# Feed-forward tiles of a graph layer woven into the gather turns: 17 of 49 tiles moved, the aggregate loaded a stage earlier, z made by ScalarE

## The chip, the core and the metric

One core of a Trainium2 chip runs the whole program. TensorE (PE, with its weight loads PEld), VectorE (DVE), ScalarE (ACT), GpSimd (POOL) and SyncE (SP) each take their instructions in order and wait for each other by semaphores; DMA is issued from SP, ACT and POOL. The metric is the device time of one execution in microseconds (us). The changed program has to be compared with the median of three runs of the program before.

## The reference, cut to what matters

6250 nodes of 512 features, 100000 edges (sorted by destination), one core, float32.

```python
xn = layernorm(x)
# gnn branch: out[v] = relu(xn @ self_w.T + self_b + (sum over edges v<-u of xn[u]) @ neigh_w.T + neigh_b)
agg = segment_sum(xn[col], row)
gnn = relu(xn @ self_w.T + self_b + agg @ neigh_w.T + neigh_b)
# mix branch: linear ("flow") attention over all nodes, then a feed-forward layer
y   = xn + flow_attention(layernorm(xn) * g1 + be1) @ Wo + bo
mix = y + gelu((layernorm(y) * g2 + be2) @ W1 + b1) @ W2 + b2
x = x + gnn + mix
# last: router, top 2 of 8 experts
x = x + moe(layernorm(x))
```

## The kernel before

Nodes are worked in 49 tiles of 128 rows. The program is a row of stages, each a block of its own with a barrier at its end; `stages(...)` in a block writes a software pipeline over the tiles for one engine, two turns to a loop pass, and the order of its parts is the order in that engine's queue. `Flow` and `Transfers` hold the semaphores: `after(t)` waits for step t, `freed(t)` for step t - 2. Three stages matter here.

**Front stage** (the block with `turn_q`, `attention`, `turn_u`, `first_products`, `turn_hidden`, `second_products` on PE; 1197 to 1622 us). For each tile: q is loaded and scaled (`scaled_q`), turned by PE, split into a high and a low part (ACT writes the high one, DVE `low_q` the low one, so that three fast products give a float32-like product), multiplied with the mixed weights; DVE adds xn (`y_statistics`, L1441), takes mean and variance; POOL makes the inverse root in two instructions (`root`, L1297 and L1299); DVE normalizes (`normal`, L1456), PE turns, two more products with Gelu between them, and `mixed` (L1467) writes the tile of xm. POOL also scatters the last edge records in this stage: 34 turns of four indirect DMAs (L212).

**Gather stage** (1624 to 2730 us). Edges have been sorted into edge tiles of 128 edges, each with one destination tile ("bucket"). y = xn @ neigh_w.T lies in memory (`y_d`), the self part in `self_d`. First SP loads the whole of `self_d` into `agg` (one transfer of 12544 KB, L1508). Then 119 turns of `GRP` = 7 edge tiles: POOL `gather` issues seven indirect DMAs that fetch 128 rows of y each (L1523); PE `spread` multiplies each with a one-hot matrix (float32, two passes, L1536) into one of seven PSUM banks `PA`; DVE `add` adds the bank to the destination tile's columns in `agg` (L1568), after reading the destination from a table. DVE also writes the one-hot matrices of the next turn (`hot`, L1552) and the row numbers of the turn after that (`indices`, L1558). Two buffers: POOL's turn t + 2 waits for PE's turn t and for `indices(t + 2)`, which stands behind the seven adds of turn t in DVE's queue.

**Light stage** (2731 to 2940 us), one tile after another: SP loads xm (L1608), POOL adds a bias (L1627), DVE adds it to relu(agg) (`x1_of`, L1674) and takes statistics, POOL makes the root (L1633, L1635), DVE writes z (`normal_z`, L1694), PE turns z, ACT and DVE split it (L1665, L1699), PE makes the router's logits (16 columns), and DVE copies them out (`logits_of`, L1704). SP stores x1 and z.

## Time and profile before

| | |
|---|---|
| median of 3 runs | 3543.35 us (3542.38 to 3543.37) |
| the profiled execution: its own time | 3537.01 us |
| the profiled execution: its span | 3535.3 us, mean granted TensorE clock 0.92 |
| busy | PE 2943.5 us (83%), DVE 2282.5 (65%), POOL 2226.5 (63%), ACT 589.2 (17%) |

The profile is of one execution. Busy time is what the trace shows for each engine; instructions that only issue a DMA are not counted for SP and ACT, while POOL's indirect DMAs, whose descriptors it makes itself, are. Idle time is put down to what ended it (`<-`), and "issue" is time in which the engine waited for nothing that the trace shows. No single engine is busy all the time, since each stage has its own limit, so the stages are read one by one.

### The profile page before, as it was taken

The page shows a single profiled execution, that of the slowest core. Times are in us where ns is not written, and L with a number is a line of the kernel's source. Part 1 is how long each engine was busy: PE and PEld are TensorE (multiplying, and loading weights), DVE is VectorE, ACT ScalarE, POOL GpSimd, SP SyncE. Part 2 cuts the span into 40 slices and gives each one's busy share as a digit, 9 for nine tenths or more (in the row PEclk, how much of TensorE's full clock was granted, in tenths as well). Part 3 has the DMA queues.
Part 4 walks back from the last instruction along what each step waited for, and adds up shares of the span by engine and source line. Part 5 has one row for each costly group of instructions (what it writes and reads, how often), then busy time and mean ns, then how long its engine had stood idle before and what let it go on. Part 6 is the DMA issues. An engine that isn't in the chain of part 4 may idle for free. (4 is left out here: it accounts for less than half of the span.)

```text
span 3535.3 us, 49945 instructions
## 1 busy us (share of the span) xinstructions
PE 2943.5 (83%) x11442; PEld 1804.0 (51%) x11443; DVE 2282.5 (65%) x3633; ACT 589.2 (17%) x993; POOL 2226.5 (63%) x2749
## 2 busy tenths in 40 slices
PE   5969999799788699994888888888886667399898
PEld 2448888455577477772222222222221565388687
DVE  9845555565666388883666666666665777466566
ACT  1013333111111134330000000000000111333233
POOL 0077777688888477611777777777775650266565
PEclk8979999899899799997999999999999556699999
DMA  2324444456556244445777777777777650577464
GB/s 96 128 71 151 152 153 152 161 197 225 194 202 230 67 128 131 131 137 223 204 208 208 208 208 208 208 208 208 208 208 159 209 201 27 176 262 258 147 196 147
DMA packets 283792, 617.97 MB, mean 175 GB/s; under 512 B 57590, under 2 KB 62975, under 8 KB 283736
## 3 DMA queue, kind: packets, MB, share of 16 engines
q0 software_dynamic: 120336, 316.41, 30.5%
q1 hardware_dynamic: 142232, 262.35, 22.0%
q10 hardware_dynamic: 21168, 38.54, 3.0%
q8 instruction: 25, 0.41, 0.0%
q14 instruction: 31, 0.25, 0.0%
HBM read 461.38 MB, written 161.39 MB: 176 GB/s over the span
## 5 line engine op out<-in xcount | busy, mean ns | idle before, releaser
L1536 PE MATMUL PA<-gathered,onehot 128*128 128x512 f32 x1666 | 915.1, 642 | 193.7 <-DMA gathered<-y_d,from 138.0
L212 POOL DMA_INDIRECT rec_d<-rec,to x782 | 892.0, 1141 | 229.1 <-issue 227.8
L1523 POOL DMA_INDIRECT gathered<-y_d,from x833 | 789.4, 948 | 236.7 <-issue 194.1
L1568 DVE TENSOR_TENSOR agg<-agg,PA 128x512 f32 x833 | 572.1, 687 | 395.8 <-PE PA L1536 329.3
L1536 PEld LDWEIGHTS PA<-gathered,onehot 128*128 128x128 f32 x1666 | 253.0, 189 | 855.4 <-DVE agg L1568 740.4
L1665 ACT ACTIVATE ZHe<-PTZ 128x512 fp32r<-128x512 f32 x49 | 29.3, 597 | 1282.6 <-PE PTZ L1645 1130.1
L2153 DVE TENSOR_TENSOR ZLm<-PTZm,ZHm 128x512 fp32r<-128x512 f32 x112 | 77.5, 692 | 143.1 <-ACT ZHm L2131 143.1
L2086 PE MATMUL PHm<-e_hi,ZHm 128*128 x448 | 137.6, 307 | 5.1 <-DVE ZLm L2153 4.3
L1552 DVE TENSOR_TENSOR onehot<-PC,row_f 128x896 f32<-128x896 f32 x119 | 129.3, 1087 | 1.9
L2050 POOL DMA_INDIRECT ZX<-zx_d,from_m x112 | 110.4, 986 | 28.3 <-issue 19.3
L1627 POOL TENSOR_TENSOR XMp<-XMp,b_rows 128x512 f32<-128x512 f32 x49 | 74.9, 1529 | 81.9 <-DMA XMp<-xm_d 81.7
L2086 PE MATMUL PHm<-e_hi,ZLm 128*128 x448 | 126.3, 282 | 0.0
L2086 PE MATMUL PHm<-e_lo,ZHm 128*128 x448 | 126.2, 282 | 0.0
L2095 PE MATMUL PTZm<-ident,ZX 128*128 128x128 f32 x448 | 69.9, 280 | 66.7 <-DMA ZX<-zx_d,from_m 66.7
L1645 PE MATMUL PTZ<-ident,Ze 128*128 128x128 f32 x196 | 54.4, 433 | 74.9 <-DVE Ze L1694 74.9
L1297 POOL TENSOR_TENSOR sc_e<-mv_e,consts 128x1 f32<-128x1 f32 x49 | 21.6, 440 | 150.0 <-DVE mv_e L1446 149.9
L1068 DVE TENSOR_REDUCE dots<-QA 128x56 f32<-128x3584 f32 x28 | 108.6, 3877 | 0.1
L2104 PE MATMUL PYm<-e_hi,HHm 128*128 x224 | 99.7, 445 | 8.9 <-DVE HLm L2173 4.3
L440 POOL TENSOR_TENSOR st_b<-st_a,consts 128x49 f32<-128x49 f32 x1 | 0.4, 441 | 167.5 <-DVE st_a L197 167.5
L1053 DVE TENSOR_TENSOR SOc<-PW,bias_self 128x512 f32<-128x512 f32 x49 | 33.7, 688 | 106.7 <-PE PW L177 106.7
L721 DVE SCALAR_TENSOR_TENSOR V<-PB_v,r_all,bias_all 128x512 f32<-128x512 f32 x49 | 36.8, 751 | 99.2 <-PE PB_v L177 99.2
L2086 PEld LDWEIGHTS PHm<-e_hi,ZHm 128*128 128x128 f32 x448 | 84.9, 190 | 23.2 <-issue 17.6
(404 smaller groups left out, 6655.0 us busy)
## 6 DMA issues: line engine op xcount, KB each, us to landing
Qc<-q_d SPq DMA_DIRECT2D x14, 1792.0 KB, 16.5
Kc<-k_d SPq DMA_DIRECT2D x14, 1792.0 KB, 11.4
gathered<-y_d,from POOLq DMA_INDIRECT x833, 3.7
xn_d<-XN SPq DMA_DIRECT2D x49, 256.0 KB
q_d<-Q SPq DMA_DIRECT2D x49, 256.0 KB, 2.0
k_d<-K SPq DMA_DIRECT2D x49, 256.0 KB
v_d<-V SPq DMA_DIRECT2D x49, 256.0 KB, 2.0
XNc<-xn_d ACTq DMA_DIRECT2D x49, 256.0 KB, 6.1
```

Source lines behind the costliest of these rows:

```text
L212: e.indirect_dma_start(dest, bass.IndirectOffsetOnAxis(to[s][0:rows, j:j + 1], 0), rec[s][0:rows, 2 * j:2 * j + 2], None).then_inc(scat.se ...
L1068: e.tensor_reduce(dots[s][:, :, i * H:(i + 1) * H], heads(QA), AX.X, ALU.add)\
L1523: e.indirect_dma_start(gathered[s][j][:, :], None, y_d, bass.IndirectOffsetOnAxis(from8[s][:, j:j + 1], 0))\
L1536: e.matmul(PA[j][:, :], onehot[s][:, j, :], gathered[s][j][:, :], start=True, stop=True)\
L1552: e.tensor_tensor(onehot[s][:, :, :], PC[:, :].unsqueeze(1).broadcast_to([P, GRP, P]), row_f[:, bass.ds(GRP * t, GRP)].unsqueeze(2).broadc ...
L1568: e.tensor_tensor(rows, rows, PA[j][:, :], ALU.add).then_inc(f_add.sem, 1)
L1627: e.tensor_tensor(XM[s][:, :], XM[s][:, :], b2_rows[:, :], ALU.add).then_inc(f_xb.sem, 1)
L2050: e.indirect_dma_start(ZX[s][:, :], None, table, bass.IndirectOffsetOnAxis(from_m[:, s:s + 1], 0))\
L2086: mm = e.matmul(PH[s % 2][:, 0:HID], a[:, s % 2, c, :], b[:, bass.ds(n, 1), c, :].rearrange("p e n -> p (e n)"), start=(c == 0 and i == 0) ...
L2095: mm = e.transpose(PTZ[s % 2][:, c, :], ZX[s][:, c * P:(c + 1) * P], ident[:, :])
L2104: mm = e.matmul(PY[s % 2][:, :], a[:, s % 2, m, :], b[:, bass.ds(n, 1), m, :].rearrange("p e n -> p (e n)"), start=(m == 0 and i == 0), st ...
L2153: e.tensor_tensor(ZL[:, s % 2, :, :], PTZ[s % 2][:, :, :], ZH[:, s % 2, :, :].bitcast(F32), ALU.subtract).then_inc(f_zl.sem, 1)
```

## The change

- `GRP` goes from 7 to 6: 139 turns of 6 edge tiles (834, one more than 833), which frees a PSUM bank for one more tile of work, `PM`.
- The front stage does the tiles 0 to 31 only (`FRONT` = 32). The other 17 (`FUSED`) are done in the gather stage, each spread over `STEPS` = 8 turns: after its six adds' place in a turn (or between them) each engine has one step of the tile. All transposes and products of such a tile go through the one bank `PM`; buffers that the records and q and k sums held are used again.
- The load of `agg` is cut into 7 transfers and issued by ACT at the head of the front stage; the adds wait for it no more.
- In the front stage, POOL's scatter of turn t stands ahead of the root of tile t - 2.
- In the light stage ACT writes z (`Identity` with a scale and a bias, for which POOL makes the bias -mean * root in two more instructions) and copies the logits; DVE does neither.

```diff
-    GRP = 7
+    GRP = 6
...
+        FUSED = 17
+        FRONT = TILES - FUSED
+        STEPS = 8
...
-                stages(e, TILES, (6, load_qs), (4, load_xn), (3, load_x), (0, store))
+                stages(e, FRONT, (6, load_qs), (4, load_xn), (3, load_x), (0, store))
...
-                for t in range(2):
-                    root(t, t)
-                    scatter(t, t)
-                stages(e, SCAT_LAST, (0, root), (0, scatter), first=2)
-                stages(e, TILES, (0, root), first=SCAT_LAST)
+                stages(e, SCAT_LAST, (0, scatter), (-2, root_of_front))
...
             @block.scalar
             def _(e):
+                for i in range(AGG_LOADS):
+                    n = TILES // AGG_LOADS
+                    e.dma_start(agg[:, i * n * D:(i + 1) * n * D].rearrange("p (t d) -> p t d", d=D),
+                                self_d[i * n * P:(i + 1) * n * P, :].rearrange("(t p) d -> p t d", p=P))\
+                        .then_inc(s_agg, 16)
...
-                e.dma_start(agg[:, :].rearrange("p (t d) -> p t d", d=D),
-                            self_d.rearrange("(t p) d -> p t d", p=P)).then_inc(s_agg, 16)
...
+                def tile(m):
+                    for k in range(STEPS):
+                        if k == 4:
+                            root(m)
+                        gather(m * STEPS + k, k % 2)
...
+                def tile(m):
+                    steps = (turn_q, attention, None, None, turn_u, first_products, turn_hidden, second_products)
+                    for k in range(STEPS):
+                        spread(m * STEPS + k, k % 2)
+                        if steps[k]:
+                            steps[k](m)
...
+                def turn(t, s, after_two=None, after_four=None, ahead=True):
+                    if ahead:
+                        hot(t + 1, 1 - s)
                     for j in range(GRP):
...
+                        add(t, j)
+                        if j == 1 and after_two:
+                            after_two()
+                        if j == 3 and after_four:
+                            after_four()
+                    if ahead and not (isinstance(t, int) and t + 2 >= turns):
+                        indices(t + 2, s)
+
+                def first_half(m):
+                    turn(m * STEPS + 1, 1, lambda: low_q(m))
+                    turn(m * STEPS + 2, 0, lambda: y_of(m), lambda: y_statistics(m))
+                    turn(m * STEPS + 3, 1, lambda: sum_up(m))
+                    turn(m * STEPS + 4, 0, lambda: normal(m))
+                    turn(m * STEPS + 5, 1, lambda: low_u(m))
+
+                def tile(m):
+                    first_half(m)
+                    turn(m * STEPS + 6, 0, lambda: bias(m), lambda: scaled_q(m + 1))
+                    turn(m * STEPS + 7, 1, lambda: low_hidden(m), lambda: xn_with_bias(m + 1))
+                    turn(m * STEPS + 8, 0, lambda: mixed(m))
...
+                    e.wait_ge(f_rs1.sem, f_rs1.after(t, 2))
+                    e.tensor_tensor(nb0[:, :], mv1[s][:, 0:1], rs1[s][:, :], ALU.mult).then_inc(f_rs1.sem, 1)
+                    e.wait_ge(f_rs1.sem, f_rs1.after(t, 3))
+                    e.tensor_tensor(nb1[s][:, :], zeros[:, 0:1], nb0[:, :], ALU.subtract).then_inc(f_rs1.sem, 1)
...
-                stages(e, TILES, (0, high_z))
+                def normal_z(t, s):
+                    e.wait_ge(f_rs1.sem, f_rs1.after(t))
+                    e.wait_ge(f_tz.sem, f_tz.freed(t))
+                    e.wait_ge(z_out.sems[s], z_out.freed(t, s))
+                    e.activation(Z[s][:, :], agg[:, bass.ds(t * D, D)], ACT.Identity, bias=nb1[s][:, :],
+                                 scale=rs1[s][:, :]).then_inc(f_z.sem, 1)
...
+                stages(e, TILES, (2, normal_z), (-2, logits_of), (0, high_z))
...
-                stages(e, TILES, (4, x1_of), (3, spread), (4, x1_statistics), (0, low_z), (-1, logits_of),
-                       (2, normal_z))
+                stages(e, TILES, (4, x1_of), (3, spread), (4, x1_statistics), (0, low_z))
```

On POOL, in the gather stage, a turn before is seven gathers behind a small instruction that paces them (`pace`); this is the second turn of the loop's pass:

```order
L1518 ISA
L1519 REGISTER_ALU
L1521 TENSOR_TENSOR pace<-zeros 128x1
L1523 DMA gathered_0<-y_d,from 128x512
...
L1523 DMA gathered_6<-y_d,from 128x512
L75 REGISTER_ALU
L75 COMPARE_AND_BRANCH
```

After, POOL has six gathers to a turn, and between the fourth and the fifth of a tile's eight turns it makes the tile's root (`sc_f`, `rs_f`):

```order
L1597 DMA gathered_5<-y_d,from 128x512
L1602 REGISTER_ALU
L1603 REGISTER_ALU
L1604 ISA
L1605 TENSOR_TENSOR sc_f<-mv_f,consts 128x1
L1606 ISA
L1607 TENSOR_TENSOR rs_f<-sc_f,consts 128x1
L1592 ISA
L1593 REGISTER_ALU
L1595 TENSOR_TENSOR pace<-zeros 128x1
L1597 DMA gathered_0<-y_d,from 128x512
```

The two root instructions and their waits have come between two turns' gathers, once in 48 gathers. On PE, between two turns of the gather stage before, one turn's last product is followed by the next turn's first:

```order
L1535 REGISTER_ALU
L1536 MATMUL PA<-gathered_6,onehot 128x512
L1532 REGISTER_ALU
L1535 ISA
L1536 MATMUL PA<-gathered_0,onehot 128x512
```

After, a tile's step stands there; this is the longest one, the twelve products with the mixed weights (`AH` and `AL` are the high and the low part), behind the second turn of a tile:

```order
L1626 MATMUL PA<-gathered_5,onehot 128x512
L177 MATMUL PM<-wmix_hi,AH 128x512
L177 MATMUL PM<-wmix_lo,AH 128x512
L177 MATMUL PM<-wmix_hi,AL 128x512
...
L1622 REGISTER_ALU
L1624 ISA
L1625 ISA
L1626 MATMUL PA<-gathered_0,onehot 128x512
```

What has moved: the next turn's first product waits behind the step. In the light stage DVE's queue before holds, for three different tiles, the low part, the copy of the logits and the writing of z, in this order:

```order
L1699 TENSOR_TENSOR ZLe<-PTZ,ZHe 128x512
L1704 ISA
L1704 TENSOR_TENSOR both<-PLG,zeros 128x16
L1691 ISA
L1693 ISA
L1694 ISA
L1694 TENSOR_SCALAR Ze<-agg,mv,rs 128x512
```

After, DVE goes from the low part straight to the next x1, and the other two stand in ACT's queue, z ahead of the logits of four tiles before and of the high part:

```order
L1924 ACTIVATE Ze<-agg,nb,rs 128x512
L1928 REGISTER_ALU
L1929 ISA
L1929 ACTIVATE both<-PLG 128x16
L1918 ACTIVATE ZHe<-PTZ 128x512
```

z is no longer behind the logits that PE has yet to make; it is behind POOL's root only.

## Rows read from the trace of the kernel before

**Rows 1.** Busy time by stretch: PE, PEld, DVE, ACT, POOL, PEclk, DMA share, GB/s

```profile
1678.00:2700.00 1022.00, 882.11 (x1610) 242.19 (x1608) 681.63 (x1042) 0.00 (x0) 790.29 (x925) 1.00 0.72 206
2752.00:2900.00 148.00, 99.90 (x458) 96.40 (x458) 108.40 (x305) 23.09 (x39) 86.63 (x117) 0.50 0.60 203
```

**Rows 2.** Line 1523, POOL's gathers: durations, first and last start, landing

```profile
L1523 POOL DMA_INDIRECT gathered<-y_d,from x833: 942/946/1041, 1631.0 to 2714.1; - x167
...
DMA to landing us min/median/max: 3.4/3.7/13.4
```

**Rows 3.** Timeline of the gather stage's start, idle time and its end in brackets

```profile
1647.39 0.95 POOL L1523 DMA_INDIRECT gathered<-y_d,from  x1 [0.30 <-issue]
1671.70 0.69 DVE L1568 TENSOR_TENSOR agg<-agg,PA 128x512 f32 x1 [39.56 <-issue]
...
1672.65 0.69 DVE L1568 TENSOR_TENSOR agg<-agg,PA 128x512 f32 x1 [0.26 <-DVE agg L1568]
...
1676.83 0.19 PEld L1536 LDWEIGHTS PA<-gathered,onehot 128*128 128x128 f32 x1 [0.24 <-issue]
...
1678.29 0.19 POOL L1521 TENSOR_TENSOR pace<-zeros 128x1 f32<-128x1 f32 x1 [29.95 <-DVE from L1558]
```

**Rows 4.** Timeline of one gather turn: start, length, engine, line, operation

```profile
1842.34 0.37 DVE L1558 COPY from<-table 128x7 int32 x1
...
1846.49 0.20 POOL L1521 TENSOR_TENSOR pace<-zeros 128x1 f32<-128x1 f32 x1
...
1846.84 0.96 POOL L1523 DMA_INDIRECT gathered<-y_d,from  x1 [0.15 <-issue]
...
1855.32 0.20 POOL L1521 TENSOR_TENSOR pace<-zeros 128x1 f32<-128x1 f32 x1
```

**Rows 5.** Timeline of the light stage, two tiles

```profile
2832.06 0.35 SPq L1608 DMA_DIRECT2D XMp<-xm_d  x1
...
2833.89 0.17 DVE L1704 TENSOR_TENSOR both<-PLG,zeros 128x16 f32 x1 [0.98 <-PE PLG L1653]
2834.30 0.55 DVE L1694 TENSOR_SCALAR Ze<-agg,mv,rs 128x512 f32 x1 [0.24 <-POOL rs L1635]
...
2835.14 1.60 POOL L1627 TENSOR_TENSOR XMp<-XMp,b_rows 128x512 f32<-128x512 f32 x1 [1.12 <-DMA XMp<-xm_d]
...
2837.77 0.17 DVE L1704 TENSOR_TENSOR both<-PLG,zeros 128x16 f32 x1 [0.72 <-PE PLG L1653]
```

**Rows 6.** Line 1467, the last step of a front tile, in 95.1 us: busy (count), PEclk, DMA, GB/s

```profile
1480.50:1575.60 95.10, 8.14 (x12) 1.00 0.40 133
```

**Rows 7.** POOL in the front stage while it scatters: count, busy, mean ns, idle before

```profile
L212 POOL DMA_INDIRECT rec_d<-rec,to x128 | 133.8, 1045 | 35.9 <-issue 35.6 <-DVE mv_e L1446 0.3
L1299 POOL TENSOR_TENSOR rs_e<-sc_e,consts 128x1 f32<-128x1 f32 x33 | 27.6, 837 | 2.6
L1297 POOL TENSOR_TENSOR sc_e<-mv_e,consts 128x1 f32<-128x1 f32 x33 | 14.9, 451 | 56.8 <-DVE mv_e L1446 56.8
```

**Rows 8.** DMA issues: KB each, us to landing

```profile
agg<-self_d SPq DMA_DIRECT2D x1, 12544.0 KB, 45.6
```

**Rows 9.** POOL in the light stage, 2732 to 2900 us: count, busy, mean ns, idle before

```profile
L1627 POOL TENSOR_TENSOR XMp<-XMp,b_rows 128x512 f32<-128x512 f32 x45 | 67.9, 1509 | 76.6 <-DMA XMp<-xm_d 76.5
L1635 POOL TENSOR_TENSOR rs<-sc,consts 128x1 f32<-128x1 f32 x43 | 24.9, 580 | 3.4
L1633 POOL TENSOR_TENSOR sc<-mv,consts 128x1 f32<-128x1 f32 x43 | 8.6, 201 | 4.6 <-DVE mv L1688 4.6
```

**Rows 10.** Timeline of PE in the front stage: first product of each kind, then the turns

```profile
1560.12 0.49 PE L177 MATMUL PO<-wmix_hi,QH 128*128 128x512 f32 x1
...
1562.98 0.28 PE L177 MATMUL PH<-w_hi,UH 128*128 128x256 f32 x1
...
1564.38 0.60 PE L1343 MATMUL PTQ<-ident,QSe 128*128 128x128 f32 x4
```

**Rows 11.** DMA queues of the whole execution: packets, MB, share

```profile
q14 instruction: 31, 0.25, 0.0%
```

More of the change, by code:

```diff
@@ L1525, in gather, with root @@
                             .then_inc(g_in[j].sems[s], 16)
-                stages(e, turns, (0, gather))
+                def root(m):
+                    e.wait_ge(f_mv.sem, f_mv.after(m))
+                    e.wait_ge(f_u.sem, f_u.after(m - 1))
+                    e.wait_ge(f_rs.sem, f_rs.after(m - 1))
+                    e.tensor_tensor(sc[:, :], mv[:, 1:2], eps_c, ALU.add).then_inc(f_rs.sem, 1)
+                    e.wait_ge(f_rs.sem, f_rs.after(m, 1))
+                    e.tensor_tensor(rs[:, :], sc[:, :], mhalf, ALU.pow).then_inc(f_rs.sem, 1)
+                def tile(m):
[3 more added lines that the diff above has]
+                        gather(m * STEPS + k, k % 2)
+                woven(e, tile)
+                for t in range(FUSED * STEPS, turns):
+                    gather(t, t % 2)
             @block.tensor
@@ new lines, in _ @@
+                woven(e, tile)
+                for t in range(FUSED * STEPS, turns):
+                    spread(t, t % 2)
+            @block.scalar
+            def _(e):
+                def tile(m):
+                    e.wait_ge(f_tq.sem, f_tq.after(m))
+                    e.wait_ge(f_ph.sem, f_ph.after(m - 1))
+                    e.activation(AH[:, :, :], PMT[:, :, :], ACT.Copy).then_inc(f_qh.sem, 1)
+                    e.wait_ge(f_tu.sem, f_tu.after(m))
+                    e.wait_ge(f_po.sem, f_po.after(m))
+                    e.activation(AH[:, :, :], PMT[:, :, :], ACT.Copy).then_inc(f_uh.sem, 1)
+                    e.wait_ge(f_hb.sem, f_hb.after(m))
+                    e.activation(HB, HB, ACT.Gelu).then_inc(f_hg.sem, 1)
+                    e.wait_ge(f_th.sem, f_th.after(m))
+                    e.wait_ge(f_pf.sem, f_pf.after(m - 1))
+                    e.activation(HH[:, :, :], PMT[:, 0:HC, :], ACT.Copy).then_inc(f_hh.sem, 1)
+                woven(e, tile)
@@ L1570, in _, with add @@
-                stages(e, turns, (1, hot), (0, add), (2, indices))
+                def add(t, j):
+                    b = e.value_load(bucket_of_tile[0:1, bass.ds(GRP * t + j, 1)], min_val=0, max_val=TILES - 1)
+                    rows = agg[:, bass.ds(b * D, D)]
+                    e.wait_ge(f_add.sem, f_add.after(t, j) if j else f_add.after(t - 1))
+                    e.wait_ge(f_emm.sem, f_emm.after(t, j + 1))
+                    e.tensor_tensor(rows, rows, PA[j][:, :], ALU.add).then_inc(f_add.sem, 1)
@@ new lines, in _ @@
+                indices(0, 0)
+                indices(1, 1)
+                hot(0, 0)
+                scaled_q(0)
+                xn_with_bias(0)
+                turn(0, 0)
+                with e.Fori(0, FUSED - 1, 1) as m:
+                    tile(m)
+                last = FUSED - 1
+                first_half(last)
+                turn(last * STEPS + 6, 0, lambda: bias(last))
+                turn(last * STEPS + 7, 1, lambda: low_hidden(last))
+                turn(last * STEPS + 8, 0, lambda: mixed(last))
@@ L1571, in gps_layer_kernel @@
+                for t in range(last * STEPS + 9, turns):
+                    turn(t, t % 2, ahead=t + 1 < turns)
         Ds.close()
+        Wm.close()
         clear_semaphores()
```

231 lines of the change are left out of this document (179 added, 52 removed).

## The prediction, as it was put on record before the run

> **What bounds the kernel now.** I looked first at the busy time by stretch, because the change touches three stages with different limits. In the gather stage [rows 1] no engine is full: in 1022 us POOL is busy 790, PE 882, DVE 682. The limit shows in the single instructions. A gather occupies POOL for 0.95 us [rows 2], and the next starts 0.30 later [rows 3], so the pitch is 1.25 us; a turn goes from 1846.49 to 1855.32 = 8.83 us, which is seven pitches and 0.08 for the pacing instruction [rows 4]. Over the stage, from the turn that starts at 1678.29 [rows 3] to the end of the last gather at 2715.05 [rows 2], 117 turns took 1036.8 us, 8.86 each. So POOL issues without a break, and PE and DVE follow. How far they are from holding it up: DVE has written the row numbers at 1842.71, and POOL takes them up at 1846.49, 3.8 us later [rows 4]. That 3.8 us is the slack on which the change lives.
>
> The stage's start is different. POOL has issued two turns by 1648.34, then stands idle for 29.95 us, because DVE's first add starts at 1671.70 only; it waited for the load of agg [rows 3]. Two rates are seen in the catching up: adds follow each other at 0.95 us (0.69 and a wait of 0.26 for the add before), and PE's passes start 0.43 apart (0.19 and 0.24), so 0.86 for an edge tile of two passes [rows 3]. PE's busy share of 86% is thus overlap of records; it works 0.86 of 1.25 us.
>
> The light stage runs in a ring: logits copied at 2833.89, z at 2834.30, then PE turns z and makes the next logits, copied at 2837.77 [rows 5]; 3.88 us a tile, at a TensorE clock of 0.50 (1.2 GHz) [rows 1]. The front stage ends one tile per 95.1 / 12 = 7.92 us at full clock [rows 6].
>
> **The change part by part.** The sum is made against the profiled execution's 3537.0 us, 6.3 under the median of 3543.35; I move it by the same 6.3 at the end.
>
> *Front stage, 17 tiles less:* 17 x 7.92 = -134.7 us. The tiles that fill and drain the pipe stay. What could be lost: now the scatter goes on to the last tile, and POOL needs 4 x (1.05 + 0.28) + 0.84 + 0.45 and an estimated 0.7 for its copies and pacing = 7.3 us a tile [rows 7], more than the drain's tiles at its quicker pace; +3 (0 to +8).
>
> *Load of agg at the front stage's head.* It took 45.6 us alone [rows 8]. It now shares the DMA engines with the weights and first tiles, whose data the stage waits for. Nothing lost if the two queues interleave well, 45 if the weights land behind all of it. ACT's seven pieces go by a queue of their own and the front stage leaves 60% of DMA free [rows 6], so I am near the lower end: +8.
>
> *The wait for agg goes:* -29 of the 29.95, the rest being the two-turn pipe's own first wait.
>
> *Six to a turn:* one gather more and 20 turns' overhead of about 0.1 us: +3.
>
> *The root on POOL.* It is issued by the engine that paces the stage, so it counts in full: 0.45 + 0.84 [rows 7], 1.3 with its gaps; 17 x 1.3 = +22 (15 with the light stage's 0.20 and 0.58 [rows 9]; 29 with waits).
>
> *POOL slowed by DVE's steps.* Indirect DMAs took 1.045 us in the front stage [rows 7] and 0.946 in the gather stage [rows 2]: 0.1 each, 0.4 us for the four of a tile, while POOL was issuing two thirds of the time. A woven tile's same DVE steps meet a POOL that issues all the time, so about 0.5 a tile: +8 (0; up to 40 if each of its SBUF steps held POOL for its length).
>
> *PE's and DVE's steps*, costed at nothing where POOL's slack hides them. A tile now has eight turns, 8 x 7.6 = 61 us. PE adds 12 products in 2.86, 12 in 1.40 [rows 10], six at 0.24, and 10 transposes, four in 0.60 [rows 10], in 1.5: 7.2 on 48 x 0.86 = 41. DVE adds ten steps of 0.4 to 0.7 and the small statistics, 7 us on two thirds of 61. Both fit. The question is whether the lateness at the worst place reaches POOL. The slack shrinks with the turn, 3.8 - 1.25 = 2.5. The worst place is the attention step: PE's next turn starts 2.86 - 0.44 = 2.4 late (0.44 is what PE idles between turns, 1.30 - 0.86). DVE's five intervals between six adds are 1.25 at POOL's pace and 0.95 when late, so it gains 1.5; but this turn also holds `y_of` (0.69, of which 0.26 fills the adds' own wait) and the statistics (about 0.95 net): the row numbers are 2.4 - 1.5 + 0.4 + 0.95 = 2.25 late. That is under 2.5, and the root's 1.3 stands on POOL just ahead of the gathers that need them. The other steps are half as long. I take 0.3 us a tile for landings that scatter (3.4 to 3.7, at most 13.4 [rows 2]): +5 (0 to 60).
>
> There is a rule that speaks against so long a loop. By the trace, instruction queue q14 fetched 0.25 MB in 31 packets, 8 KB each, over the whole run [rows 11]: the short loops were not fetched again. The Trainium skill, Runtime: NRT & Kernel Launch, section Instruction fetch mechanics, says that an engine's instruction memory holds two blocks of 16 KiB (more on PE), filled in sequence, and that a branch back out of that window waits for a fetch. DVE's loop now is eight turns long instead of two; by the rule's two blocks it may or may not fit. By the trace this costs 0; what the rule would cost is a rival below.
>
> *Light stage.* z leaves the ring: it waits for POOL's root only, and the logits' copy is off DVE. What is late next: POOL, with 1.51 + 0.58 + 0.20 [rows 9] and two more instructions like the 0.20 one, 2.69, and four to five gaps of 0.08 = 3.1 us a tile; and xm's two buffers: from the load's issue at 2832.06 to its bias at 2835.14 is 3.1 [rows 5], then bias 1.5, x1 0.7 (as long as an add [rows 3]), and SP's issue 0.35 [rows 5]: 5.7 for two tiles, 2.85. PE's work at half clock is 99.9 us in a stretch of 148 [rows 1], some 38 tiles: 2.6, under both. I take 3.15; 42 tiles in the ring x (3.88 - 3.15) = -30 (0 if POOL's waits chain up, -43 at 2.85).
>
> **Sum:** -134.7 + 3 + 8 - 29 + 3 + 22 + 8 + 5 - 30 = -144.7. The profiled execution becomes 3392, the median 3543.3 - 144.7 = 3398 us.
>
> **The rivals.**
>
> *The weave holds POOL up.* PE's and DVE's lateness adds over turns, and each tile stops POOL for 2 to 6 us. For it: the margin at the attention turn is only 0.25 us, and one late turn starts the next late, as the one-hot matrix and the row numbers (some 1.3 us together) fall between two adds. Against it: the seven other turns gain 1 to 1.5 us each. 17 x 4 = 68 less 5: about 3461 (3430 to 3500).
>
> *The light stage gains nothing.* Its POOL chain is four dependent instructions now; with bias at its longest and gaps of 0.2 it reaches 3.8. Then 3428. Against it: POOL waits for DMA for 76.6 us of the stretch [rows 9], which is room for 45 x 0.55.
>
> *The loop is fetched again: slower than before.* At each of 16 passes DVE stands until its first block lands, and again at each block's end. The slack takes 2.5 us of it. For a fetch that costs what a gather's landing does, 3.7 [rows 2], the price is 16 x 1.2 = 19 us, and 3417. The other side is reached from 144.7 / 16 = 9 us beyond the slack, 11.5 us a pass: three such fetches one after another, more with contention; then 3545 to 3570. By the rule this would happen if the loop lay over three blocks. For it: no loop of DVE was so long. Against it: the gather stage alone made some 58 loop passes, and the whole run fetched 31 packets.
>
> *The change does less than it says:* agg's load delays the front stage by its own length. Then 37 us more, 3435.
>
> **How the numbers follow.** The forecast and what lies within 30 us of it has 0.60; the weave that holds POOL up 0.19; a light stage without gain or a front stage delayed 0.12; the refetched loop on the slow side 0.05; something better (POOL roots at the low price, light at 2.85, no contention: 3355) 0.04. The predicted time is the first's. The range 3355 to 3470 leaves out the upper half of the held-up cases (0.08), the slow side (0.05) and little below. Faster by over 0.2% (7 us), the least that a measurement of this kernel can tell from no change: 0.93; within it 0.02; slower 0.05.
>
> **What would show each step right or wrong.** Front stage: 31 ends of tiles at 7.9 us, its weights landing within 8 us of before. Gather stage: POOL's idle time ahead of a gather still "issue" at 0.30, its longest wait at the start near 1 us, not 30; 139 turns in about 1095 us from first to last gather; the two root rows at 1.3 us together. If the weave holds POOL up, gathers that wait for DVE's row numbers or for PE will have hundredths grown to microseconds at turns 8m + 3 to 8m + 5. If the loop is fetched again, queue q14 has some 50 packets more, and DVE gaps of microseconds at every eighth turn. Light stage: x1 every 3.15 us, POOL without waits for DMA. The prediction is wrong above all if lateness chains from turn to turn, since 17 tiles multiply each microsecond.

## The result, and the profile after

The changed kernel takes 3400.8 us (median of 4 runs, 3398.0 to 3402.1) where the kernel before takes 3543.4: a ratio of 0.9597, 95% interval 0.9581 to 0.9614. Forecast were 3398 us. The medians differ by 142.6 us. The profiled execution took 3401.0 us, 136.0 less than the 3537.0 of before, which was 6.3 us under its median; the sum had said 144.7 less.

Set against its stages, the 136.0 us come apart as follows; each is the difference of two starts that the timelines give, after minus before. Up to the first finished tile of the front stage +16.7 (1264.7 against 1248.0); from the first to the last finished tile -135.1 (236.7 against 371.8); from there to the first gather +1.4; from the first to the last gather +16.2 (1099.3 against 1083.1); from the last gather to the last add -1.6; from the last add to the last copy of logits -33.6; after that nothing. The rows with these starts (count, shortest, median and longest ns, first and last start in us), before and after in turn; the gathers of before are in [rows 2]:

```profile
L1467 DVE TENSOR_TENSOR XMe<-PF,XMe x49: 671/680/691, 1248.0 to 1619.8; 128x512 f32<-128x512 f32 x49
L1486 DVE TENSOR_TENSOR XMe<-PF,XMe x32: 679/681/692, 1264.7 to 1501.4; 128x512 f32<-128x512 f32 x32
...
L1597 POOL DMA_INDIRECT gathered<-y_d,from x834: 942/949/1520, 1514.0 to 2613.3; - x167
...
L1568 DVE TENSOR_TENSOR agg<-agg,PA x833: 675/687/690, 1671.7 to 2728.8; 128x512 f32 x167
L1712 DVE TENSOR_TENSOR agg<-agg,PA x834: 669/687/691, 1520.3 to 2626.4; 128x512 f32 x167
...
L1704 DVE TENSOR_TENSOR both<-PLG,zeros x49: 163/175/176, 2752.6 to 2932.2; 128x16 f32 x42, 128x16 f32<-128x16 f32 x7
L1929 ACT ACTIVATE both<-PLG x49: 161/163/185, 2654.0 to 2796.2; 128x16 f32 x44, 128x16 f32<-128x16 f32 x5
```

The busy times of the gather stage and of the light stage, as in [rows 1] (columns: stretch, its length, busy time and count of PE, PEld, DVE, ACT, POOL, then the granted clock, the DMA share and GB/s):

```profile
1600.00:2580.00 980.00, 857.67 (x2112) 341.25 (x2111) 717.54 (x1201) 30.93 (x62) 756.22 (x902) 0.99 0.73 215
2620.00:2800.00 180.00, 133.26 (x596) 124.84 (x596) 107.70 (x303) 69.48 (x149) 138.02 (x255) 0.52 0.66 219
```

The gather stage carries 17 tiles more and still looks as it did: POOL is busy 77% of it, as before, at full TensorE clock. In the light stage POOL's share has grown from 59 to 77%, at 0.52 of the clock, the lower level of 1.2 GHz, as before.

The front stage's start, timelines of ACT and DVE (brackets: idle time before, and what ended it):

```profile
1195.64 28.06 ACTq L1379 DMA_DIRECT2D agg<-self_d  x7
1223.75 1.70 ACT L1384 ACTIVATE w_hi<-w_raw,g2col 128x256 fp32r<-128x256 f32 x4 [42.80 <-issue]
...
1215.04 0.87 DVE L1416 TENSOR_SCALAR be_wide<-ones,be2col 128x128 f32<-128x128 f32 x4 [33.37 <-DMA brow<-in_L_mix_b_dram]
1226.64 1.67 DVE L1420 SCALAR_TENSOR_TENSOR w_lo<-w_raw,g2col,w_hi 128x256 fp32r<-128x256 f32 x4 [10.72 <-ACT w_hi L1388]
```

Two things make it late. The weights land 11 us later than before (`be_wide` started at 1204.08 there), since they share the DMA engines with agg. And ACT is held for 28 us by handing out agg's seven pieces, so that `w_hi`, for which the weights had landed at 1215, starts at 1223.75; DVE's `w_lo` waits 10.7 us for it. Of the 16.7 us some 11 belong to the weights; the rest, 5 to 6 us, is an estimate for ACT's hold. The front tiles themselves follow quicker than in [rows 6], one each 236.7 / 31 = 7.64 us.

The gather stage, beside [rows 2, 4]: POOL by lines from 1500 to 2640 us (count, busy, mean ns, idle before and what ended it), then what POOL waited for from 1530 to 2580 us (us in total, times, longest):

```profile
L1597 POOL DMA_INDIRECT gathered<-y_d,from x834 | 804.6, 965 | 234.6 <-issue 200.7 <-PE PA L1626 21.9 <-DVE mv_f L1753 4.6
L1595 POOL TENSOR_TENSOR pace<-zeros 128x1 f32<-128x1 f32 x139 | 28.2, 203 | 26.9 <-DVE from L1705 20.2 <-issue 4.5 <-PE PA L1626 0.2
L1607 POOL TENSOR_TENSOR rs_f<-sc_f,consts 128x1 f32<-128x1 f32 x17 | 9.7, 572 | 1.3
L1605 POOL TENSOR_TENSOR sc_f<-mv_f,consts 128x1 f32<-128x1 f32 x17 | 3.4, 203 | 0.3
```

```profile
POOL gathered L1597 <- issue: 190.2, 679, 0.5
...
POOL pace L1595 <- DVE from L1705: 12.5, 13, 1.8
```

The 30 us in which POOL waited for agg [rows 3] are gone. Most of POOL's idle time is still the 0.30 us between two gathers. What is new: gathers take 965 ns on average instead of 948 (834 x 0.017 = 14 us), and 13 times POOL waits for DVE's row numbers. Twelve of these waits stand 63 us apart, or a multiple of it; 63 us is one pass of DVE's loop over woven tiles. The timelines of DVE and POOL at the start of such a pass:

```profile
1657.19 0.96 DVE L1699 TENSOR_TENSOR onehot<-PC,row_f 128x768 f32<-128x768 f32 x1 [4.06 <-PE PA L1626]
...
1664.40 0.20 POOL L1595 TENSOR_TENSOR pace<-zeros 128x1 f32<-128x1 f32 x1 [1.15 <-DVE from L1705]
```

At the first instruction of the pass DVE stands for 4.06 us, and one turn later POOL waits 1.15 us for it. The queue of instruction fetches from 1600 to 2580 us (packets, MB, share), where before the whole run had 31 packets [rows 11]:

```profile
q14 instruction: 74, 0.61, 0.2%
```

The light stage, beside [rows 5, 9]: one tile on POOL's timeline. A tile's x1 comes every 148.6 / 48 = 3.10 us, and POOL works through five instructions without a wait.

```profile
2699.46 1.27 POOL L1876 TENSOR_TENSOR XMp<-XMp,b_rows 128x512 f32<-128x512 f32 x1
2700.68 0.19 POOL L1882 TENSOR_TENSOR sc<-mv,consts 128x1 f32<-128x1 f32 x1
2700.95 0.55 POOL L1884 TENSOR_TENSOR rs<-sc,consts 128x1 f32<-128x1 f32 x1
2701.58 0.73 POOL L1886 TENSOR_TENSOR nb<-mv,rs 128x1 f32<-128x1 f32 x1
2702.39 0.19 POOL L1888 TENSOR_TENSOR nb<-zeros,nb 128x1 f32<-128x1 f32 x1
2702.53 1.27 POOL L1876 TENSOR_TENSOR XMp<-XMp,b_rows 128x512 f32<-128x512 f32 x1
```

### The profile page after: what moved, and what is told of

The parts are those of the page before. It is cut to its first block and busy times, and to the rows that moved or that the text cites. A ratio compares the mean times of both kernels' runs of the same rounds, so it can differ in the third digit from the quotient of the medians.

```text
span 3399.3 us, 49751 instructions
## 1 busy us (share of the span) xinstructions
PE 2864.6 (84%) x11444; PEld 1833.4 (54%) x11445; DVE 2230.7 (66%) x3576; ACT 609.6 (18%) x1075; POOL 2261.5 (67%) x2868
## 5 line engine op out<-in xcount | busy, mean ns | idle before, releaser
L1626 PE MATMUL PA<-gathered,onehot 128*128 128x512 f32 x1668 | 855.4, 628 | 161.9 <-DMA gathered<-y_d,from 132.8
L1597 POOL DMA_INDIRECT gathered<-y_d,from x834 | 804.6, 965 | 234.6 <-issue 200.7
L1626 PEld LDWEIGHTS PA<-gathered,onehot 128*128 128x128 f32 x1668 | 275.9, 190 | 678.4 <-DVE agg L1712 383.6
L1699 DVE TENSOR_TENSOR onehot<-PC,row_f 128x768 f32<-128x768 f32 x139 | 132.2, 951 | 55.9 <-PE PA L1626 45.2
L1679 ACT ACTIVATE AH<-PM 128x512 fp32r<-128x512 f32 x17 | 10.2, 597 | 545.6 <-PE PM L1643 545.6
L720 DVE SCALAR_TENSOR_TENSOR KT<-PB_k,r_all,bias_all 128x512 f32<-128x512 f32 x49 | 36.8, 751 | 92.0 <-PE PB_k L177 92.0
L2379 ACT ACTIVATE HBm<-HBm,w_m 128x256 f32<-128x256 f32 x112 | 57.1, 510 | 221.3 <-DVE HBm L2401 221.3
L457 PE MATMUL ps_pos<-placed,ident 128*128 128x391 f32 x100 | 58.5, 726 | 42.3 <-DVE placed L531 42.3
## 6 DMA issues: line engine op xcount, KB each, us to landing
Kc<-k_d SPq DMA_DIRECT2D x14, 1792.0 KB, 10.7
```

Of the source, the lines that this page charges most:

```text
L457: mm = e.matmul(ps_pos[:, h, 0:HALF], ident[:, :], placed[j % 2][:, h * HALF:(h + 1) * HALF], start=(j == 0), stop=(j == PAIRS - 1))
L1597: e.indirect_dma_start(gathered[s][j][:, :], None, y_d, bass.IndirectOffsetOnAxis(from8[s][:, j:j + 1], 0))\
L1626: e.matmul(PA[j][:, :], onehot[s][:, j, :], gathered[s][j][:, :], start=True, stop=True)\
L1699: e.tensor_tensor(onehot[s][:, :, :], PC[:, :].unsqueeze(1).broadcast_to([P, GRP, P]), row_f[:, bass.ds(GRP * t, GRP)].unsqueeze(2).broadc ...
```

## The experiments

Each kernel is timed against the kernel before on its own chip, and the medians of before differ by chip (3543 where the change was timed, 3535 to 3539 here). So kernels are compared by their ratios. The changed kernel has 0.9597, and 0.9592 in the second timing below; 0.9594 is used, and a difference of two ratios is known to about 0.0018, some 6 us.

**The changed kernel once more.** No edit.

> The changed kernel itself once more, on the same chip as the other kernels of this call, since the kernel before took 3534.5 us on the chip of the first four experiments and 3543.4 on the one where the change was timed. Expected: a ratio to before of 0.9597 again (0.958 to 0.962). Then of the first four, the written-out loop (0.9549) is 17 us faster than the changed kernel, and agg one piece a turn (0.9630) and agg late (0.9635) are 12 to 13 us slower. Rival: the ratio itself differs by chip, 0.962 or more; then those three differences shrink or turn.

Measured: 3393.3 us, ratio 0.9592 (0.9579 to 0.9605). The ratio holds across chips. In this execution the gather stage took 1094.1 us and not 1099.3. In three kernels below, which change nothing in this stage (agg one piece a turn, the light stage undone, minus mean on VectorE), it took 1092.3, 1087.6 and 1093.0: the same code varies by 12 us, with a mean of 1093.

**VectorE's loop written out.**

```diff
-                with e.Fori(0, FUSED - 1, 1) as m:
+                for m in range(FUSED - 1):
                     tile(m)
```

> VectorE's loop over 16 woven tiles is written out, sixteen times the same code; nothing else changes. Theory: VectorE stands 2.6 to 4.4 us ahead of the one-hot matrix at the start of 13 of the 16 passes (starts 63 us apart), while its code is fetched again (74 packets on q14 in the stage, none in the same stage before); POOL's pacing instruction waits for row numbers 12.5 us in 13 cases, 1.8 us at the longest, at the same places. Code without a jump back is fetched ahead of use, so those waits go and the time falls by 10 to 14 us: about 3389. Rival one: the gap is work of that turn (bias and scaled q of the turn before) and no fetch; then it stays, and the time with it, within 3 us of 3401. Rival two: 6,500 instructions in a row can't be fetched as fast as they run; then VectorE stands at each block, and the kernel is slower by 10 us or more.

Measured: 3375.5 us, ratio 0.9549 (0.9536 to 0.9562), so 0.0045 or 16 us less than the changed kernel. First to last gather: 1078.4 us, 16 and 21 less than in the two executions of the changed kernel. Its POOL waits from 1530 to 2580 us and its instruction fetches from 1600 to 2580 us:

```profile
POOL pace L1595 <- DVE from L1705: 0.6, 1, 0.6
```

```profile
q14 instruction: 40, 0.33, 0.1%
```

DVE's gaps ahead of the one-hot matrix are gone too: no wait of that instruction is left among DVE's waits. So the gap was the jump back, whose code had to be fetched again, 74 packets in 15 passes. The waits are 12 of the 16 us; the rest is that all gathers together take 796.0 us instead of 801.4 (second execution), 11 of them over 1.05 us instead of 30. Why gathers are long at all comes out two experiments further on. Neither rival holds: the same work without the jump has no gap, and 6,500 instructions in a row run without stops that show. The rule that the prediction had weighed (the Trainium skill, Runtime: NRT & Kernel Launch, section Instruction fetch mechanics: a branch out of the window waits for its page) describes what happened: 15 gaps and 74 packets with the jump, none and 40 without.

**POOL's root twice.** Two more instructions after each root, into tiles that nothing reads.

```diff
+                    e.tensor_tensor(sc_x[:, :], zeros[:, 0:1], eps_c, ALU.add).then_inc(f_rx.sem, 1)
+                    e.wait_ge(f_rx.sem, f_rx.after(m, 1))
+                    e.tensor_tensor(rs_x[:, :], sc_x[:, :], mhalf, ALU.pow).then_inc(f_rx.sem, 1)
```

> POOL does two more small instructions of the same kind (sum and power, into tiles that nothing reads) right after each of the 17 roots of the gather stage. Theory: POOL paces the gather stage without a break, so what it executes counts in full: 17 x (0.20 + 0.57 and two gaps of 0.1) = 16.5 us, 3417 (3413 to 3421). Rival: POOL waits elsewhere in each woven tile for the matrix products or for VectorE anyway, and such a wait takes the two instructions in: less than 5 us, 3401 to 3406.

Measured: 3398.8 us, ratio 0.9618 (0.9604 to 0.9631), 0.0024 or 8 us more: between the two. The profiled gather stage took 1099.2 us, 6 over the mean of the five executions with the changed kernel's code. POOL by lines, 1500 to 2640 us:

```profile
L1600 POOL DMA_INDIRECT gathered<-y_d,from x834 | 794.1, 952 | 234.7 <-issue 203.2 <-PE PA L1633 20.7 <-DVE from L1712 4.3
...
L1614 POOL TENSOR_TENSOR rs_x<-sc_x,consts 128x1 f32<-128x1 f32 x17 | 9.4, 551 | 1.3
...
L1612 POOL TENSOR_TENSOR sc_x<-zeros,consts 128x1 f32<-128x1 f32 x17 | 3.1, 180 | 0.0
```

The added instructions take 12.5 us, as expected, but all gathers together take 794.1 instead of 804.6: 10.5 less. No wait had taken them in (POOL's waits for row numbers are 10.2 us instead of 12.5); gathers became shorter. In the changed kernel 34 gathers take over 1.05 us, and every one of them runs beside a DVE step whose operands all lie in SBUF: 15 beside `sum_up`, 14 beside `normal`, the other five beside `scaled_q` and `xn_with_bias`. POOL's timeline of one case, and DVE's at the same time (`records<-records,qsum` is `sum_up`):

```profile
1611.03 1.42 POOL L1597 DMA_INDIRECT gathered<-y_d,from  x1 [0.30 <-issue]
...
1610.94 0.69 DVE L1759 TENSOR_TENSOR records<-records,qsum 128x512 f32<-128x512 f32 x1
```

With the longer root 11 gathers are left over 1.05 us, since the gathers now start at other moments of these steps: `sum_up` starts shortly before a gather (0.08 to 0.33 us) in 15 of 17 tiles of the changed kernel, and in 3 of 17 here (0.25 to 0.48 us).

**A VectorE step beside the gathers of the kernel before.**

```diff
+                        if j == 1:
+                            wide = (columns if s else PC)[:, :].unsqueeze(1).broadcast_to([P, D // P, P])
+                            e.wait_ge(f_scr.sem, f_scr.after(t - 1))
+                            e.tensor_tensor(scratch[:, :].rearrange("p (c n) -> p c n", n=P), wide,
+                                            scratch_in[:, :].rearrange("p (c n) -> p c n", n=P), ALU.add)\
+                                .then_inc(f_scr.sem, 1)
```

> The kernel before, with one more VectorE step of 512 columns after the second add of each gather turn (it writes a tile that nothing reads): in odd turns both its operands lie in SBUF, in even turns one is read from PSUM. Theory: in the changed kernel 34 of 834 gathers took over 1.05 us instead of 0.95, and all but three of them ran beside a VectorE step without a PSUM operand (sum of x and y in 15 of 17 tiles, normalization in 14 of 17), none beside a step that reads PSUM alone; so a step on SBUF alone holds POOL's gather up. Then the gathers of odd turns are longer where the step falls, by 0.1 to 0.4 us a turn, those of even turns stay at 0.95, and the time grows by 6 to 25 us over the 3538 of before. Rival: the long gathers come from the woven tile's own loads and stores, which share the DMA engines; then neither kind of turn changes, and the time stays within 4 us.

Measured: 3540.5 us against 3535.1, ratio 1.0015 (1.0006 to 1.0024), +5.5 us. Six gathers take over 1.05 us, 1.33 at the longest, all six beside the step on SBUF alone (59 such steps), none beside the 60 with an operand in PSUM. One of them, POOL's and DVE's timelines:

```profile
2014.98 1.15 POOL L1525 DMA_INDIRECT gathered<-y_d,from  x1 [0.30 <-issue]
...
2014.62 0.69 DVE L1576 TENSOR_TENSOR scratch<-columns,scratch_in 128x512 f32<-128x512 f32 x1
```

The direction is the theory's, and this kernel has no woven tile's loads and stores in that stage, so these are not needed. What decides can be read from the same trace, since the steps start at all moments of a gather. The step on SBUF alone was running at a gather's start, having started 0.17 to 0.50 us before it, in eight cases: all eight gathers are longer, 1.33 down to 1.01 us, and each ends about 1.50 us after the step's start (above, 2014.62 + 1.51 = 2016.13). The step with an operand in PSUM had started 0.05 to 0.48 us before a gather in 42 cases: these gathers take 0.94 to 0.95 us. Where a step starts after the gather, the gather takes 0.96 us at most here, with either kind. `sum_up` in the changed kernel follows the same sum: the 15 long gathers end 1.50 us after its start. A gather of 0.95 us that starts over 0.55 us after the step ends later than that anyway. So the theory holds with a condition, that the step has started at most half a microsecond before the gather, and the size was wrong because that is so for 8 of 59 steps here.

The six long gathers add 1.2 us, and first to last gather is 1083.9 us against 1083.1 in the kernel before; where the rest of the 5.5 us lies is not shown. The Trainium skill, SBUF — State Buffer, section Who interferes with whom, states that a VectorE instruction with two SBUF inputs contends with a GpSimd instruction that reads SBUF. The traces agree for the six long gathers here and for 20 of the 34 in the changed kernel; the other 14 run beside `normal`, which has one such input (and two columns of scalars), and of which that sentence says nothing.

**Agg one piece a turn.** ACT hands out each piece at the end of one of its first turns.

```diff
+                def agg_piece(i, s):
+                    if isinstance(i, int) and i < AGG_LOADS:
...
-                stages(e, FRONT, (1, high_u), (1, gelu), (4, high_q), (1, high_hidden))
+                stages(e, FRONT, (1, high_u), (1, gelu), (4, high_q), (1, high_hidden), (1, agg_piece),
+                       peel=AGG_LOADS)
```

> The seven pieces of agg are issued by ScalarE one a turn, over the first seven turns of the front stage, instead of all seven ahead of the weights' preparation. Theory: the 16.7 us by which the changed kernel's first mixed tile is late (1264.7 against 1248.0) is ScalarE held for 28.06 us by issuing seven large transfers, so that w_hi starts at 1223.75; one piece a turn takes some 4 us of a ScalarE that has over 5 us free in each turn, so the first mixed tile comes back to 1249 to 1252, and the whole falls by 13 us (10 to 16): 3388. Rival: the start is late because agg's 6 MB share the DMA engines with weights and first tiles, wherever they are issued; then the first tiles are held as before and the time stays within 4 us of 3401.

Measured: 3403.7 us, ratio 0.9630 (0.9617 to 0.9643), 0.0036 or 13 us more. The start is mended (first finished tile at 1247.5, and `be_wide` starts at 1204.49 again), and ACT needs only 0.4 us to hand out a piece; but from the first to the last finished tile it is 266.4 us instead of 236.7. Its waits from 1250 to 1335 us:

```profile
ACT HG L1393 <- DVE HB L1473: 67.0, 7, 10.9
DVE XMe L1484 <- DMA xm_d<-XMe: 38.1, 7, 6.8
```

`sum_up` waits for the store of the tile two before it, since xm has two buffers: 5.4 us a tile, where the changed kernel waits 0.8 (10.4 us in 13 tiles). A turn with a piece takes 13 us. Both theories were wrong in this: the 12.8 MB (not 6, as the rival has it) cost more beside running tiles, where every store is waited for, than at the head, where the pipe is empty.

**Agg in the gather stage, as before.**

```diff
+                e.dma_start(agg[:, :].rearrange("p (t d) -> p t d", d=D),
+                            self_d.rearrange("(t p) d -> p t d", p=P)).then_inc(s_agg5, 16)
...
+                    if isinstance(t, int) and t == 0 and j == 0:
+                        e.wait_ge(s_agg5, 16)
```

> The load of agg goes back to the head of the gather stage as one transfer on SyncE's queue, as in the kernel before; weave and light stage stay. Theory: the front stage starts 16.7 us earlier, and the first add waits for agg again, 29 us of POOL's idle time at its longest; the sum is +12 (8 to 16): about 3413. Rival: a gather stage that starts late because agg is late loses less, since VectorE catches up at 0.95 us an add while the woven steps wait too; then the time is 3401 or less, and the load in the front stage was worth nothing.

Measured: 3404.9 us (3399.6 to 3408.2), ratio 0.9635 (0.9622 to 0.9648), 0.0041 or 14 us more, as the theory had it. The first finished tile is at 1247.4; in exchange POOL's third turn:

```profile
1543.44 0.19 POOL L1592 TENSOR_TENSOR pace<-zeros 128x1 f32<-128x1 f32 x1 [31.75 <-DVE from L1702]
```

**The light stage undone.** z and the logits' copy on DVE, two instructions a root, by the lines of before.

```diff
-                stages(e, TILES, (2, normal_z), (-2, logits_of), (0, high_z))
+                stages(e, TILES, (0, high_z))
...
-                stages(e, TILES, (4, x1_of), (3, spread), (4, x1_statistics), (0, low_z))
+                stages(e, TILES, (4, x1_of), (3, spread), (4, x1_statistics), (0, low_z), (-1, logits_of),
+                       (2, normal_z))
```

> The light stage goes back to z and the copy of the logits on VectorE and two instructions a root on POOL; weave and agg's load stay as changed. Theory: the stage's 33.6 us between last add and last copy of the logits come from it alone: 3.88 us a tile again instead of 3.10, +34 (31 to 37): 3435. Rival: part of the 33.6 comes from agg and xm being laid out or loaded otherwise since the other edits; then 10 to 25 us.

Measured: 3427.9 us, ratio 0.9691 (0.9678 to 0.9704). On the same chip that is 34.6 us more than the changed kernel: all of the stage's 33.6 us. What it waits for, 2640 to 2780 us, is the ring again:

```profile
ACT ZHe L1914 <- PE PLG L1902: 118.0, 36, 3.3
POOL XMp L1876 <- DMA XMp<-xm_d: 50.0, 36, 2.0
```

**Minus mean times root on VectorE.**

```diff
+                def minus_mean(t, s):
+                    e.wait_ge(f_rs1.sem, f_rs1.after(t))
+                    e.tensor_scalar(nb1[s][:, :], mv1[s][:, 0:1], -1.0, rs1[s][:, :], ALU.mult, ALU.mult)\
+                        .then_inc(f_nb1.sem, 1)
...
+                stages(e, TILES, (4, x1_of), (3, spread), (4, x1_statistics), (2, minus_mean), (0, low_z))
```

> In the light stage the two instructions that make minus mean times root move from POOL to one small instruction on VectorE. Theory: POOL paces the light stage (x1 every 3.10 us, which is bias 1.27, root 0.19 and 0.55, the two moved ones 0.9 together, and gaps; it waits for DMA only 22.6 us in nine cases); without them POOL needs 2.1, and the next bound, which the prediction put at 2.85 by xm's two buffers, shows: 45 x 0.25 = 11 us less (8 to 30): about 3389. Rival: the ring of z, transposes, router and buffers of two sets the 3.10, and one more hop between engines makes it longer; then no gain, 3401 to 3415.

Measured: 3458.1 us, ratio 0.9777 (0.9764 to 0.9791), 65 us more than the changed kernel; the whole loss lies in the light stage. Its waits from 2640 to 2820 us:

```profile
ACT Ze L1921 <- DVE nb L1959: 125.3, 39, 3.7
...
DVE ZLe L1954 <- ACT ZHe L1915: 64.8, 39, 1.7
POOL XMp L1877 <- DMA XMp<-xm_d: 67.3, 40, 2.0
```

The edit made a new ring: DVE's small step stands behind x1 and the statistics; ACT's z waits for it; ACT's high part comes behind z; DVE's low part waits for that, and the next x1 behind it. 4.4 us a tile. The rival had named the cause, not the size. Whether POOL paces the stage, this kernel can't tell.

**The small step first, and VectorE's loop written out.**

```diff
-                stages(e, TILES, (4, x1_of), (3, spread), (4, x1_statistics), (0, low_z))
+                stages(e, TILES, (2, minus_mean), (4, x1_of), (3, spread), (4, x1_statistics), (0, low_z))
```

> VectorE's woven loop written out, and in the light stage minus mean times root as one VectorE instruction again, but now first in VectorE's turn, ahead of x1. In the earlier trial it stood behind x1 and the statistics, so that ScalarE's z waited for it 3.3 to 3.7 us a tile and the low part of z, which waits for ScalarE, came last: 4.8 us a tile. Theory: with the small step first, z on ScalarE (0.81 + 0.16 + 0.59) runs beside x1 and statistics, POOL needs 2.1 a tile, VectorE 2.7 to 2.9: x1 every 2.8, some 13 us less in the light stage, and 17 less by the written-out loop: a ratio to before of 0.951 (0.949 to 0.954). Rival: VectorE, which now waits for POOL's root in each turn, closes a ring of bias, root, small step, x1 of 3.1 or more; then only the 17 us remain, 0.955 or above, and x1 every 3.1 to 3.5 us.

Measured: 3376.0 us, ratio 0.9551 (0.9538 to 0.9564): no less than the written-out loop alone. x1 comes every 145.1 / 48 = 3.02 us, against 3.10 in the changed kernel and 3.05 in its second execution. POOL has 0.9 us less to do a tile and stands instead (2620 to 2780 us):

```profile
POOL XMp L1877 <- DMA XMp<-xm_d: 43.2, 45, 1.2
```

Here x1 stands behind the small step, and that behind POOL's root, which it waits for in each tile (22.2 us, 46 times); POOL's bias waits for xm's load, and the load for x1 two tiles before. A ring like the rival's, with xm's load in it, fits these waits, at a little under the rival's 3.1. In the changed kernel x1 doesn't stand behind the root, so how far under POOL's 3.1 xm's two buffers alone would lie (the prediction had 2.85) is not shown. The earlier trial's 4.8 us a tile in the expectation was 4.4.

**Eight tiles woven instead of 17.**

```diff
-        FUSED = 17
+        FUSED = 8
```

(and the gather turns behind the last woven tile in loops of two turns on POOL, PE and DVE)

> Only 8 of 49 tiles are woven into the gather turns, 41 stay in the front stage; the 75 gather turns that are left run in loops of two turns. Theory: a tile in the front costs 236.7 / 31 = 7.64 us, a woven one 63.1 - 8 x 7.59 = 2.4 us (8 turns took 63.1 us on average, a turn with nothing in it 7.59), so nine tiles cost 9 x 5.2 = +47 (42 to 53): 3448. Rival: the gather stage's lateness does not go by tiles (PE and VectorE are late by a fixed amount, or the turn of six alone makes it longer): then the woven tiles were free, and +69: 3470.

Measured: 3457.4 us, ratio 0.9769 (0.9756 to 0.9783), 64 us more than the changed kernel on the same chip. The front stage's finished tiles span 307.9 us, 71.2 more for nine tiles: 7.9 each, a little over the 7.64 expected here, and the prediction's 7.92. The 64 us are nearer to the rival's 69 than to the theory's 47. But the gather stage hardly shrinks (1091.7 us against 1094.1). What POOL waited for from 1590 to 2080 us, first here, then in the changed kernel's second execution:

```profile
POOL pace L1596 <- DVE from L1714: 20.4, 8, 3.9
```

```profile
POOL pace L1595 <- DVE from L1705: 5.7, 6, 1.2
```

The same eight turns in the same loop cost 20.4 us of waiting here. At the first instruction of a pass DVE stands 3.8 to 5.5 us, there 2.8 to 4.4; and here it stops a second time in each of the six passes, for 1.5 to 2.3 us before the pass's second add, which waits 0.25 us there. DVE's timeline of one pass here, then the second add of a pass there:

```profile
1664.82 0.96 DVE L1708 TENSOR_TENSOR onehot<-PC,row_f 128x768 f32<-128x768 f32 x1 [4.53 <-PE PA L1631]
1665.87 0.69 DVE L1721 TENSOR_TENSOR agg<-agg,PA 128x512 f32 x1
1668.51 0.69 DVE L1721 TENSOR_TENSOR agg<-agg,PA 128x512 f32 x1 [1.95 <-PE PA L1631]
```

```profile
1657.21 0.69 DVE L1712 TENSOR_TENSOR agg<-agg,PA 128x512 f32 x1 [0.25 <-PE PA L1626]
```

The idle time is put down to PE, but the second stop falls between two register instructions of DVE's own queue, and q14 has two packets from 1660.3 to 1664.8 us and one from 1666 to 1668.5: it looks like another fetch. Together the stops are some 2.7 us a pass longer, and POOL waits some 2.4 us a pass more. So the price of a refetch isn't fixed: the loop's code is the same, and what stands behind it is not. That where the code lies makes the difference is likely, and was not tried. Nine tiles fewer save about 9 x 1.1 us (a pass of the written-out loop takes 61.9 us, eight turns without a tile 60.8), and these waits take them back.

**Agg by pieces in the gather stage**, on top of the two edits before. Seven pieces on SP's queue, each with its own semaphore; an add waits only for the piece its bucket lies in. It relies on this case's data: edge tiles lie in the order of their buckets, and each bucket has one at least.

```diff
+                for i in range(AGG_LOADS):
+                    e.dma_start(agg[:, i * n * D:(i + 1) * n * D].rearrange("p (t d) -> p t d", d=D),
+                                self_d[i * n * P:(i + 1) * n * P, :].rearrange("(t p) d -> p t d", p=P))\
+                        .then_inc(s_agg5[i], 16)
...
+                    if piece < AGG_LOADS and (GRP * t + j) % (TILES // AGG_LOADS) == 0:
+                        e.wait_ge(s_agg5[piece], 16)
```

> As the kernel with the written-out loop and the small step first, and agg is loaded at the head of the gather stage in seven pieces of seven tiles on SyncE's queue, each with a semaphore of its own; the adds of edge tile i wait for the piece i / 7 alone, since edge tiles come in the order of their buckets (every bucket has at least one here). Theory: the front stage gains back its 16.7 us, and a piece lands about each 7 to 9 us beside the gathers, as fast as the turns (7.6 us) need them: POOL waits 0 to 8 us in all, so 9 to 17 us less than the kernel without it: a ratio lower by 0.003 to 0.005. Rival: 12.8 MB beside gathers that keep the DMA engines at 0.7 land at a third of the pace, and the first turns wait for each piece, 25 us or more: then it is slower by 8 us or more than the kernel without it.

Measured: 3362.2 us, ratio 0.9507 (0.9494 to 0.9520), 0.0044 less than the kernel without it (14 us by the medians, on the same chip), 31 us less than the changed kernel: the fastest here. The first finished tile is at 1247.8, and POOL's waits from 1470 to 1700 us have hardly grown (7.6 us, once, in the kernel without it):

```profile
POOL pace L1595 <- DVE from L1705: 11.1, 4, 7.7
```

## Why the prediction was right, step by step

**Front stage, 17 tiles less:** right. -135.1 and +1.4 behind the last tile, against -134.7 and +3.

**Agg's load at the head, +8:** right in kind, half the size; +16.7. The step that was too small said "ACT's seven pieces go by a queue of their own". The queue was their own, but the weights beside them landed 11 us later, and ACT stood 28 us to hand them out, with `w_hi` queued behind, which makes the rest. The bounds (0 to 45) held it.

**The wait for agg, -29:** right. POOL's 30 us are gone, and come back as 31.75 when agg is loaded late.

**POOL's own additions:** the root cost 17 x (0.20 + 0.57) and gaps, 14.7 us, the low end of its bounds (22 was taken). Slower gathers cost 14 us instead of 8, some 9 of them in the 29 beside `sum_up` and `normal`, as the term supposed, only that it counts where such a step starts shortly before a gather. Twenty turns more and one gather are about 3. POOL paces the stage, but "counts in full" was too simple: doubling the root cost 8 us of an expected 16.5, because other gathers got shorter.

**Lateness, +5:** the size was off, and the reason too. Not the attention turn, whose margin the prediction worked out, but the loop's jump back made DVE late, 12.5 us in 13 waits. Without the jump the time falls by 16 us, but 5 of these come from gathers that start at better moments. That is the third rival's mechanism, which the sum had put at 0 because short loops had fetched nothing again; its 19 us for a fetch of 3.7 us was near (DVE stood 2.6 to 4.5 us, of which POOL saw 1 us a wait). Its slow side didn't come near. With agg's wait gone the gather stage adds up: -30 + 14.7 + 14 + 12.5 + 3 = +14, measured +16.2; the sum had +9. That it came so near is in part luck: the root was 7 us too dear, slower gathers and lateness 6 and 7 too cheap, and the +5 stood for another mechanism.

**Light stage, -30:** -33.6. z left the ring, and the tile takes 3.10 us for 3.15 forecast. POOL's chain was right as the next limit, but its 3.1 us was met by luck: the bias takes 1.27 us and not 1.51, the two added instructions 0.81 together and not 0.40.

So terms that were too small by 9 and 7 us (head of the front stage, gather stage) stand against some 7 us that the front tiles, the last gather's landing and the light stage gave beyond their terms: -136 for -145 in the profiled executions. The forecast of 3398 lies nearer, 2.8 us from the median, because it was moved up by 6.3 us for a profiled execution of before that ran under its median, and the one after did not: that is luck too.

## What to carry to other kernels

When a long body goes into a loop, look at the start of each pass: a gap that returns once a pass, with instruction packets that a short loop doesn't have, is code being fetched again, and writing the loop out is worth a trial. A load moved ahead to hide it has two prices: the engine that hands it out, and the stores and loads of running tiles that share the DMA engines; here it was cheapest where nobody waits for either, in pieces that arrive as they are used. Here a VectorE step on SBUF alone that starts shortly before a gather makes the gather longer; which one meets which can change with any edit, so a few microseconds either way say little of the edit itself. Before a small instruction moves to an idle engine, read what it is queued behind there: 0.2 us behind the wrong wait cost 65 us.

## What was not expected of the hardware

Handing out seven loads of 1.8 MB held ACT for 28.06 us and, in the last experiment, SP for 41.20 us, while single ones between tiles took 0.4 us each. The same loop's pass start cost DVE 2.8 to 4.4 us in one program, and 3.8 to 5.5 with a second stop of 1.5 to 2.3 in another. Gathers beside a DVE step on SBUF alone took up to 1.43 us instead of 0.95 (the stage's first, beside two such steps, 1.52), and whether one did hung on the step starting at most half a microsecond before it; none of 42 that started so behind a step with an operand in PSUM was longer. In the light stage POOL's bias took 1.27 us, 1.51 when z ran on DVE [rows 9], and one of the two small instructions that follow the root mostly took 0.5 to 0.7 us where the same shape elsewhere takes 0.19; what holds it was not tried.
